# Order of work at both ends of an attention and expert layer, with fillers for TensorE

**Trace summary.** The page is one execution under the profiler, slowest core; times in us unless marked ns, Lnnn a source line. Parts: engine busy times, 40 slices in busy tenths (PEclk is TensorE's granted clock), DMA queues, the critical chain, the costliest instruction groups (busy, mean ns, idle before and its releaser), DMA issues.

```text
span 472.5 us, 7131 instructions; the slowest of 8 cores (465.0 to 472.5 us)
## 1 busy us (share of the span) xinstructions
PE 425.4 (90%) x2653; PEld 202.3 (43%) x2653; DVE 333.2 (71%) x663; ACT 269.7 (57%) x476; POOL 165.0 (35%) x187
## 2 busy tenths in 40 slices
PE   1699999999868999988888888899899999999996
PEld 1348746657334322221212122123355566556655
DVE  5854475845787889999999999966564954344435
ACT  2574255276354467888888888896536222322240
POOL 2997826993416100201012010165032322322240
PEclk9988888888888788999999999999999999999999
DMA  7992000000101124100000000000000000000002
GB/s 223 292 278 61 1 0 1 1 0 1 45 1 33 44 70 107 42 1 24 8 18 26 1 24 9 18 1 2 0 2 1 0 1 2 1 1 0 1 0 90
DMA packets 16597, 16.95 MB, mean 36 GB/s; under 512 B 2865, under 2 KB 15026, under 8 KB 16562
## 3 DMA queue, kind: packets, MB, share of 16 engines
q1 hardware_dynamic: 16418, 16.39, 12.4%
q10 hardware_dynamic: 144, 0.10, 0.1%
HBM read 12.16 MB, written 1.05 MB: 28 GB/s over the span
## 4 chain that ended last, share of the span: by engine, by line
PE 73%; ACT 11%; DVE 11%; issue 3%; POOL 1%; DMA 1%; SPq 0%; DVEq 0%; ACTq 0%; POOLq 0%
PE bank L1126 38%; PE bank L1410 12%; ACT r L1070 9%; PE bank L1398 9%; PE bank L1230 4%; PE bank L1140 2%; DVE r L1560 2%; DVE r L1681 2%; PE bank L1420 2%; PE bank L1309 1%; DVE row_max L1774 1%; DVE xT L1580 1%; DVE bn L1541 1%; DMA x_tok<-in_L_attn_x_dram 1%; PE bank L1184 1%
## 5 line engine op out<-in xcount | busy, mean ns | idle before, releaser
L1070 ACT ACTIVATE r<-bank 128x512 f32<-128x512 f32 x256 | 130.9, 602 | 19.0 <-PE bank L1398 18.9
L1774 DVE TENSOR_REDUCE row_max<-bank 128x1 f32<-128x512 f32 x224 | 136.1, 680 | 1.6 <-PE bank L1309 0.6
L1398 PE MATMUL bank<-q_stack,k_stack 64*128 64x512 f16 x256 | 74.8, 385 | 13.9 <-ACT r L1070 12.5
L1309 PE MATMUL bank<-k_stack,q_stack 64*128 64x512 f16 x256 | 78.8, 395 | 1.9 <-DVE row_max L1774 1.0
L1410 PE MATMUL bank<-r 128*32 128x512 f32 x512 | 68.8, 609 | 2.0 <-ACT r L1070 0.9
L882 POOL TENSOR_TENSOR r<-r 128x512 f16<-128x512 f32 x32 | 37.4, 1170 | 75.8 <-ACT r L1088 74.3
L1081 ACT ACTIVATE r<-bank 128x512 f32<-128x512 f32 x32 | 19.0, 597 | 76.0 <-PE bank L1126 76.0
L1398 PEld LDWEIGHTS bank<-q_stack,k_stack 64*128 64x128 f16 x256 | 18.0, 94 | 90.4 <-ACT r L1070 77.8
L1845 DVE TENSOR_TENSOR r<-r,bank 128x512 f32<-128x512 f32 x32 | 21.9, 685 | 46.4 <-PE bank L1126 45.1
L1126 PE MATMUL bank<-xT,wg_hi 128*128 128x512 f16 x128 | 43.3, 379 | 0.0
L1126 PE MATMUL bank<-xT,wu_hi 128*128 128x512 f16 x128 | 43.3, 379 | 0.0
(11 more groups left out here) (239 smaller groups left out, 731.2 us busy)
## 6 DMA issues: line engine op xcount, KB each, us to landing
k_stack<-in_L_ffn_Wg_dram SPq DMA_DIRECT2D x1, 2048.0 KB, 10.7
q_stack<-in_L_ffn_Wu_dram SPq DMA_DIRECT2D x1, 2048.0 KB, 19.9
q_stack<-r SPq DMA_DIRECT2D x18, 64.0 KB, 2.3
k_stack<-r SPq DMA_DIRECT2D x18, 64.0 KB, 2.3
x_tok<-in_L_attn_x_dram SPq DMA_DIRECT2D x4, 256.0 KB, 4.0
wd_hi<-in_L_attn_w_dram SPq DMA_DIRECT2D x1, 1024.0 KB, 9.9
wd_lo<-in_L_attn_w_dram SPq DMA_DIRECT2D x1, 1024.0 KB, 12.8
r<-in_L_ffn_Wd_dram SPq DMA_DIRECT2D x4, 256.0 KB, 2.8
```

The costliest lines, as they stand in the source:

```text
L1070: act.activation(probs[:, tile % P_SLOTS, :], col_bank((exp_done, tile + 1))[:], ACT.Exp, scale=SCALE).then_inc(exp_done, 1)
L1309: return pe.matmul(bank[row_bank[n]][:], qs[rows, g, hh % PH, it * P:(it + 1) * P], keys[rows, hh % PH], start=first, stop=last)
L1398: pe.matmul(col_bank((exp_done, tile + 1))[:], ks[rows, g, hh % PH, jt * P:(jt + 1) * P], qs[rows, g, hh % PH, ib * NB:(ib + 1) * NB], sta ...
L1774: dve.tensor_reduce(row_max[:, u % 2, it, hh, jb:jb + 1], bank[row_bank[n]][:], AX_X, ALU.max)\
```

**Timings so far.**

| what | value |
|---|---|
| time, median of 3 runs (range) | 475.29 us (474.82 to 475.73) |
| profiled execution, its own time | 474.25 us |
| span of that execution, slowest core (core 5) | 472.5 us |
| span of the 8 cores | 465.0 to 472.5 us |
| mean granted TensorE clock: core 5, core 2 | 0.933, 0.989 |
| PE busy, DVE busy, ACT busy, POOL busy | 425.4, 333.2, 269.7, 165.0 us |
| the chain that ended last: PE, ACT, DVE | 73%, 11%, 11% |

**Task.**

```python
x = x + linear_attention_and_gelu_ffn(norm(x))       # layer 0
x = x + narrow_ffn(norm(x))                          # 64 units, each a relu net of 16
# 16 heads of 16; scores of 1024 tokens by 1024 tokens
q, latent = x @ Wq + bq, x @ Wl + bl                 # of norm(x)
k, v = latent @ Wk + bk, latent @ Wv + bv
out = softmax(q k^T * SCALE) v ; x = x + out @ Wo + bo
# 8 experts on norm(x), all of them computed for all tokens
w = routing_weights(norm(x) @ Wr)
h = silu(norm(x) @ Wg[e]) * (norm(x) @ Wu[e])
x = x + sum_e w[:, e] * (h @ Wd[e])
```

**Change tried.**

- TensorE does 16, 22 and 2 transposes of the identity ahead of, between and behind the transposes of the first norm.
- The second half of the norm ahead of the narrow network (NORM_EXPAND) is done in two pairs of tokens, and its transposes go to banks 6 and 7; DVE does two of the narrow network's sums ahead of the next norm's output.
- Where the maxima of unit 0 are turned, the two differences of the row tiles come first, and there are fewer unread matmuls.
- Units 6 and 7 are copied out of PSUM by DVE.
- The gate product of j = 1 goes ahead of the second projection, that of j = 3 ahead of the router norm's second transposes, and the router's products are done in two halves.

```diff
+COPIED_BY_DVE = (6, 7)
-T_BANK = (4, 0, 0, 4, 0)
+T_BANKS = ((4, 5, 6, 7), (0, 1, 2, 3), (0, 1, 6, 7), (4, 5, 6, 7), (0, 1, 2, 3))
+BY_PAIRS = ((NORM_EXPAND, 1),)
...
+        def out_of_unit(eng, u):
+            g, ib = divmod(u, IB)
+            eng.wait_ge(av_done, BURSTS * (u + 1))
+            to, src = oT[:, g, ib * NB:(ib + 1) * NB], bank[OUT_BANK][:]
+            if u in COPIED_BY_DVE:
+                eng.tensor_copy(to, src).then_inc(o_done, 1)
+                return
...
+            eng.activation(to, src, ACT.Copy).then_inc(o_done, 1)
...
-            rstds(NORM_EXPAND, 1, 0)
+            for part in range(2):
+                rstds(NORM_EXPAND, 1, 0, part)
...
-                if n == MAX_TILES + 4:
+                if n == MAX_TILES + 8:
                     maxima_to_rows(0)
...
-                if r == 0 and u:
-                    out_of_unit(u - 1)
-            out_of_unit(UNITS - 1)
+                if r == 0 and u and u - 1 not in COPIED_BY_DVE:
+                    out_of_unit(act, u - 1)
...
+            def first_pair_transposes(norm, i):
+
+                n = T_OF_NORM[norm]
+                pe.wait_ge(norm_done, norm * TT + HT * i + 2)
+                for c in range(KC):
+                    for t in range(2):
+                        pe.transpose(bank[T_BANKS[n][KC * i + c]][:, t * P:(t + 1) * P],
+                                     n_tok[:, HT * i + t, c * P:(c + 1) * P], ident[:])
...
+            def keep_array_busy_early(products):
+
+                for _ in range(products):
+                    pe.transpose(bank[3][:, 0:P], ident[:], ident[:])
+
+            keep_array_busy_early(16)
+            transposes(NORM_IN, 0)
+            keep_array_busy_early(22)
+            transposes(NORM_IN, 1)
+            keep_array_busy_early(2)
...
             expand_out(0)
-            keep_array_busy(5)
+            first_pair_transposes(NORM_EXPAND, 1)
+            keep_array_busy(2, 5)
             transposes(NORM_EXPAND, 1)
-            keep_array_busy(1)
+            keep_array_busy(1, 5)
...
             for n in JOINED:
-                if n == MAX_TILES + 4:
-                    pe.wait_ge(excess_done, DIFFERENCES_AHEAD_OF_MAXIMA)
-                    keep_array_busy(4, OUT_BANK)
-                    maxima(0)
-                    keep_array_busy(1, OUT_BANK)
-                if n == MAX_TILES + 8:
-                    keep_array_busy(2, OUT_BANK)
                 for part in range(2):
                     for k in range(2):
                         difference(n + k, part)
+                if n == MAX_TILES + 4:
+                    pe.wait_ge(excess_done, DIFFERENCES_AHEAD_OF_MAXIMA)
+                    keep_array_busy(2, OUT_BANK)
+                    maxima(0)
+                    keep_array_busy(1, OUT_BANK)
                 for k in range(2, 4):
                     row_tile(n + k)
...
             gate_up(0)
 
+            pe.wait_ge(o_done, UNITS)
+            gate_up(1, (0,))
             pe.wait_ge(att1_done, UNITS)
             for tp in range(2, 4):
                 for t in range(2):
                     out_attention(tp, t)
-
-            pe.wait_ge(o_done, UNITS)
-            for j in range(1, 3):
-                gate_up(j)
+            gate_up(1, (1,))
+            gate_up(2)
+            gate_up(3, (0,))
             transposes(NORM_ROUTER, 1)
-            for j in range(3, 6):
-                gate_up(j)
+            gate_up(3, (1,))
...
             pe.wait_ge(x3_done, 1)
-            for t in range(TT):
...
+            router_logits(range(HT))
+            gate_up(4)
+            gate_up(5)
+            router_logits(range(HT, TT)).then_inc(route_full, 1)
...
+            norm_apply(NORM_EXPAND, 1, x_tok, n_tok, part=0)
             residual1(3)
-            norm_apply(NORM_EXPAND, 1, x_tok, n_tok)
+            norm_apply(NORM_EXPAND, 1, x_tok, n_tok, part=1)
             residual2(0)
             xT_los(T_EXPAND, 1)
             residual2(1)
+            sums(1, range(2))
             norm_apply(NORM_PROJECT, 0, x_tok, n_tok)
-            sums(1, range(4))
+            sums(1, range(2, 4))
             xT_los(T_PROJECT, 0)
             sums(1, range(4, PAIRS))
...
             def invert_sums(k):
                 u, place = TURN_ORDER[k], k % TURN_PLACES
                 g, ib = divmod(u, IB)
+                if u in COPIED_BY_DVE:
+                    out_of_unit(dve, u)
                 dve.wait_ge(o_done, u + 1)
```

More of the change, by code:

```diff
@@ L99, with rstd_count, tokens_of @@
 HT = TT // IB
+BY_PAIRS = ((NORM_EXPAND, 1),)
+def rstd_count(norm, s, part=None):
+    last = (norm, s)
+    halves = [(n, i) for n in range(norm + 1) for i in range(IB) if (n, i) <= last]
+    count = sum(2 if half in BY_PAIRS else 1 for half in halves)
+    return count - 1 if last in BY_PAIRS and part == 0 else count
+def tokens_of(s, part=None):
+    if part is None:
+        return range(s * HT, (s + 1) * HT)
+    return range(s * HT + 2 * part, s * HT + 2 * part + 2)
 MH = P // DH
@@ L574, in weigh_sums @@
                .then_inc(att0_done[t % 2], 1)
+        def out_of_unit(eng, u):
[5 more added lines that the diff above has]
+                return
+            if u in (0, GROUPS * IB // 2):
+                eng.wait_ge(first_k_loaded if u else first_q_loaded, STACK_LOADED)
+                for loaded in (k_loaded if u else q_loaded):
+                    eng.wait_ge(loaded, STACK_LOADED)
+            eng.activation(to, src, ACT.Copy).then_inc(o_done, 1)
         def scale_outputs(eng, k):
@@ L751, in x_centres, with rstds @@
                 pool.tensor_tensor(centre[:, half], zeros[:], scaled_mean[:, half], ALU.subtract).then_inc(centre_done, 1)
[L753 to L757, removed]
+            def rstds(norm, s, which_eps, part=None):
+                tokens = tokens_of(s, part)
+                at, n = slice(tokens[0], tokens[-1] + 1), len(tokens)
+                pool.wait_ge(stats_done, norm * TT + tokens[-1] + 1)
+                pool.tensor_tensor(var_eps[:, at], mv[:, at, 1], eps[:, which_eps, 0:n], ALU.add)\
                     .then_inc(eps_added, 1)
-                pool.wait_ge(eps_added, norm * 2 + s + 1)
-                pool.tensor_tensor(rstd[:, half], var_eps[:, half], neg_half[:], ALU.pow)\
+                pool.wait_ge(eps_added, rstd_count(norm, s, part))
+                pool.tensor_tensor(rstd[:, at], var_eps[:, at], neg_half[:, 0:n], ALU.pow)\
                     .then_inc(rstd_done, 1)
@@ L908, in xT_his @@
                         act.wait_ge(xT_full, 4 * n + k + 1)
-                        act.activation(xT[0][:, c, at], bank[T_BANK[n] + k][:], ACT.Copy).then_inc(xT_hi_done, 1)
+                        act.activation(xT[0][:, c, at], bank[T_BANKS[n][k]][:], ACT.Copy).then_inc(xT_hi_done, 1)
                     elif c:
@@ L913, in xT_his @@
                         for to in (xT[0][:, c, at], gtmp[n][:, k, :]):
-                            act.activation(to, bank[T_BANK[n] + k][:], ACT.Identity, bias=beta[:, c:c + 1],
+                            act.activation(to, bank[T_BANKS[n][k]][:], ACT.Identity, bias=beta[:, c:c + 1],
                                            scale=gamma[:, c:c + 1]).then_inc(last_affine, 1)
@@ L1138, in transposes @@
                 for c in range(KC):
-                    for t in range(HT):
-                        last = pe.transpose(bank[T_BANK[n] + KC * i + c][:, t * P:(t + 1) * P],
+                    for t in range(HT) if (norm, i) not in BY_PAIRS else (2, 3):
+                        last = pe.transpose(bank[T_BANKS[n][KC * i + c]][:, t * P:(t + 1) * P],
                                             (n_tok[:, HT * i + t] if normed is None else normed[:, t])
@@ L1149, in x_cols, with keep_array_busy @@
                 return lambda part, c: xT[part][:, c, lo:hi]
-            for i in range(IB):
-                transposes(NORM_IN, i)
+            def keep_array_busy(products, idle=7):
+                for _ in range(products):
+                    pe.matmul(bank[idle][:], ident16[:], wkv0[0][:, 0, :], start=True, stop=True)
+            def keep_array_busy_early(products):
+                for _ in range(products):
+                    pe.transpose(bank[3][:, 0:P], ident[:], ident[:])
[4 more added lines that the diff above has]
+            keep_array_busy_early(2)
             pe.wait_ge(split_kv.done, 1)
@@ L1325, in difference @@
                     row_product(n, ks_negated[g], False, True).then_inc(rows_full, 1)
-            def keep_array_busy(products, idle=7):
-                for _ in range(products):
-                    pe.matmul(bank[idle][:], ident16[:], wkv0[0][:, 0, :], start=True, stop=True)
             pe.wait_ge(attT0_done, 4)
@@ L1470, in _, with gate_up @@
             values(UNITS * BURSTS - 1)
-            def gate_up(j):
+            def gate_up(j, products=(0, 1)):
                 e, i, m = GATE_ORDER[j]
@@ L1475, in gate_up @@
                     pe.wait_ge(hmoe_done, j - 1)
```

(48 more changed lines are left out.)

**Predicted.** The prediction took PE as carrying most of the chain that ended last, so idle or slowed PE time and earlier serial waits count. Terms summed to 4.7 us, taken as 4.2 for the next wait: 471.1 us, range 468.0 to 474.3.

**Outcome.** The edit saved 1.0% of the run time.

The changed kernel took 470.85 us (median of 6 runs) beside 475.75 us for the kernel before: a ratio of 0.9898, 95% interval 0.9872 to 0.9924, or 4.9 us less.

What follows compares the result with a forecast made beforehand.

Steps and rivals of the forecast that it cites:

- Start: First norm's second-half transposes and first key and value products: fillers give full rate, 0.8 plus 1.1 less 0.3, counted 1.5 us.
- Narrow network: Norm ahead of the narrow network: half the 1.27 us of transposes hidden, 0.4 us; two sums fill DVE's wait, 0.6 us.
- this risk: In the narrow network, the two early sums can also hold the norm back; 0.6 us was the net gain allowing for it.
- Maxima: Ahead of the attention: differences before the maxima shrink DVE's 1.36 us wait; maxima load lands later, so 0.8 us.
- End: End of attention: ACT loses one 0.60 us copy, 0.4 us; a gate product fills PE's 1.05 us wait, 1.0 us.
- Router in halves: Router: the halves move products between busy stretches; counted as nothing.
- The way to the other side: Granted clock on core 5, 0.933 mean: busier stretches before the attention keep it low longer, about 477 us; slower 0.08.

**Why the prediction was right, and where its terms were off.**

The main cause of the measured 4.9 us is that waits and slow steps are taken out of separate stretches of one serial chain, and that the savings add up. On a second chip, alone on the kernel before, moving the differences ahead of the maxima gave 1.6 us, the changed end 1.5 us and the fillers 0.9 us. On a third chip undoing the narrow network's part alone (the norm in pairs of tokens, and the two early sums) cost 0.6 us by the times, and 1.6 us by the median span of cores 0 to 3, the die with the higher clock there. Together these are 4.6 or 5.6 us, beside 4.9 us measured for the whole and 5.3 on the third chip. On the second chip the interval of each part reaches about half a us to either side, so this shows the adding up to about one. No part carries most of it: on the second chip the change without the fillers still gained 3.15 us (0.67%).

The predicted time of 471.1 us and its range, 468.0 to 474.3, hold the measured 470.85. The way is the one that was forecast: separate waits, added up. The sum of 4.7 us was nearly what came, but that is partly luck, as the maxima gave 0.8 us more than their term, and the start and the narrow network by the figures above together 1.0 us less. Taking off 0.5 us for what the next wait would meet was not needed: 4.2 us were forecast and 4.9 came.

- *Start, predicted 1.5 us (its parts, 0.8 and 1.1 less 0.3, add up to 1.6).* The fillers alone gave 0.9 us; on the third chip, taking them out of the whole change cost 2.1 us by the times and 1.4 us by cores 0 to 3. The mechanism is as predicted: transposes in 1.09 us instead of 1.97, products 0.215 us apart instead of 0.43. By the rows the 22 fillers between the two halves did it. The first 16 were followed by 4.39 us of idle, and the eight transposes behind them still took 1.97 us; no run leaves out the 16 alone. Why the fillers give more inside the change than alone isn't settled. With the fillers alone the slowest cores spent 132.4 to 132.7 us behind the second projection and the other four 131.5 to 131.9, which took back a part of the gain.
- *Narrow network, predicted 1.0 us (0.4 for the pairs of tokens, 0.6 for the sums).* This is the term that failed in one step. The pairs were worth more than predicted: the first product into the network comes 0.7 us nearer to the sums ahead of it on all 32 cores that have them. The step that failed is that two sums fill most of DVE's 1.41 us wait for the norm's root. They wait for ACT's relu themselves, which waits for TensorE's products, and they stand in order ahead of the norm's output. That output came 1.8 us behind its statistics on every core without the part, and with it 2.5 us where the products came 0.215 us apart, 2.8 at 0.26 and 3.6 to 3.8 at 0.43. What the sums save behind the norm made this good only where TensorE was quick: from the statistics to the network's last products it was 10.7 us without them, and with them 9.85 us at 0.215, but 11.1 at 0.43. In the slowest core of the first traces, at 0.43, it was 11.8 us, and 1.1 us of a 1.76 us lead was lost there. The prediction had named this risk and priced it too low. This also fits the second chip, where six of eight cores without the fillers ran these products at 0.43 us and the maxima and the end alone (3.1 us) account for what the change without the fillers gained (3.15 us).
- *Maxima, predicted 0.8 us.* Alone they gave 1.6 us. Two DVE waits of 1.47 and 0.41 us became one of 0.64, and the later load of the maxima's rows, which had made the prediction cautious, held the first score tile for only 0.25 us. In the traces compared the stretch up to the first score tile became 0.7 us shorter. The prediction left out what lies behind it: on the second chip the exponentials start 0.41 us after that tile instead of 0.74, and the attention from there to its end is another 0.3 us shorter.
- *End, predicted 1.4 us (0.4 for the copies, 1.0 for the gate product).* Alone it gave 1.5 us. The copy of unit 6 taken from ACT made the stretch from the first exponential to the router's norm 0.5 us shorter (151.3 against 151.8 us). The traces show the 1.05 us of idle TensorE filled, and a rest that is 1.4 us shorter, with one gate product less in it. The last copy was not as long on DVE as on ACT, as the prediction had it, but 0.69 us against 0.60. No run takes the copies by themselves.
- *Router in halves, predicted nothing.* No run takes it by itself, so this stays untested.
- *The way to the other side: a longer stretch of low grant on core 5.* In the traces of the kernel before and of the changed kernel the stretch did come to every core (a mean clock of 0.92 to 0.93 on all eight instead of on cores 4 and 5). It did not cost the time, because the slowest core had had that grant before; core 2, which had not, went from 465.0 to 466.7 us. On two other chips, kernels with the fillers ran at about the same mean clock as kernels without them (0.967 and 0.971 on the third), so the fillers are not shown to be the cause. What set the grant of the first two traces stays open.

**What to carry to other kernels.**

Where many small waits stand in one serial chain, price each from its own stretch and expect them to add up as long as the engine behind it has no spare time. Fill a wait with work that needs nothing but what is already there: the gate product filled the gap ahead of the projection whole, while two sums that themselves wait for ACT held the norm behind them back by 0.7 to 2.0 us and paid only where TensorE's products came quickly. Place fillers right before the work that is to run fast: the 22 that ended 0.77 us ahead of eight transposes had them run in 1.09 us, and the 16 that ended 4.39 us ahead did nothing that the trace shows.

**What the runs showed of the hardware that was not expected.**

The same kernel before took 470.94, 475.75 and 479.86 us in three sets of runs, the first and the last of these on different chips, 1.9% apart, which is more than the whole change is worth. The granted clock differed with it: in the set at 475.75 us it was 0.93 on two of eight cores and up to 0.99 on the rest, at 470.94 us 0.96 to 0.98 on all, and at 479.86 us 0.95 on one die and 0.97 on the other. The ratio of the whole change was nevertheless 0.9898 in the set at 475.75 us and 0.9890 in the one at 479.86 us. A part worth 0.2% can only be read within one such set.

Where the grant isn't lowered further, eight transposes mostly take 1.97 us or 1.09 us, and the idle time just before them doesn't decide which. In one trace of the changed kernel, at the same spot behind the narrow network's first products, they took 1.97 us behind 2.69 us of idle on core 0 and 1.09 us behind 2.68 us on core 1; the products ahead of that idle time came 0.215 us apart on both.
